# A state-space mixer's loop: keeping Y with a copy, and moving the steps that stand beside the scans

### What is the reference?

```python
x = x + mixer(ctx_1024, _layernorm(x), ...)       # x is 4 x 256 tokens of 256 features
...
# the mixer, for each of 256 channels e, 16 states n, over the 256 tokens of each of 4 sequences
u = silu(conv(in_proj(ctx)))
delta = softplus(dt_proj(x_proj(u)) + b)
state[e, n] = state[e, n] * exp(delta[e] * A[e, n]) + (delta[e] * u[e]) * B[n]
y[e] = sum over n of state[e, n] * C[n]
y = (y + D * u) * silu(z)                          # z = _layernorm(x)
```

### What does the change do?

The edits, all in `mixer_block`:

- Y of the first half is no longer read by the gate product. ACT copies it from PSUM to `yz` at step 18, PE's skip term for the second half waits for that copy (`y_kept`) instead of the gate product, and the gate product runs in place on `yz` in SBUF, at step 19 instead of 16.
- `hstd` and `nmr` of the first norm leave POOL (three operations) and become two on DVE, at step 2.
- Other steps move: DVE's residuals from 19, 21 to 21, 22 (the statistics with the second), `norm_lo` from 24, 27 to 27, 30; PE's transposes of `yz` from 18, 20 to 20, 21, those of `xn` from 22, 25 to 25, 28; ACT's weights from 20, 21, 23 to 20, 22, 27, the last `gate_parts` from 22 to 21; POOL's `gu_low` from 21, 23, 26 to 20, 22, 27, `down_low` from 22, 25, 27 to 21, 24, 30, and the norm's `rstd` and `nmr` from 24 to 23. ACT's `xn` (24) and `norm_hi` (26, 29) stay.

```diff
         def gated_out(dve, h):
-            dve.wait_ge(y_added, DS * (h + 1))
-            if h == 1:
+            if h == 0:
+                dve.wait_ge(y_kept, 1)
+            else:
+                dve.wait_ge(y_added, STEPS)
                 dve.wait_ge(yT, 2)
...
-                y = Y[:, g * HALF:(g + 1) * HALF]
+                y = yz[:, g, :] if h == 0 else Y[:, g * HALF:(g + 1) * HALF]
...
                     if k == DS:
-                        pe.wait_ge(yz_ready, 1)
+                        pe.wait_ge(y_kept, 1)
                         skip(1)
...
-                    if k == DS + 6:
+                    if k == DS + 9:
                         norm_turned(pe, sh, after, 0, 0, TURN)
-                    if k == DS + 9:
+                    if k == DS + 12:
                         pe.wait_ge(after.hi, 1)
...
+                    if k == DS + 2:
+                        act.wait_ge(y_added, DS)
+                        act.activation(yz[:, :, :], Y.rearrange("p (g t) -> p g t", g=G), ACT.Copy).then_inc(y_kept, 1)
...
-                    if k == DS + 8:
+                    if k == DS + 7:
                         pool.wait_ge(after.var, 1)
...
+                    if k == 2:
+                        dve.wait_ge(ln_rstd, 1)
+                        dve.tensor_scalar(hstd[:, :], rstd[:, :], 0.5, None, ALU.mult).then_inc(ln_step, 1)
+                        dve.wait_ge(ln_step, LN_VAR + 1)
+                        dve.scalar_tensor_tensor(nmr[:, :], mv[:, :, 0], -1.0, hstd[:, :], ALU.mult, ALU.mult).then_inc(ln_step, 1)
-                    if k == DS:
+                    if k == DS + 3:
                         gated_out(dve, 0)
```

More of the change, by code:

```diff
@@ L164, in mixer_block @@
         SP_W, SP_T, SP_R, DELTA, DU = (lambda h, n=n: 5 * h + n for n in (1, 2, 3, 4, 5))
-        LN_VAR, LN_SHIFT = 2 * NT + 1, 4
+        LN_VAR, LN_SHIFT = 2 * NT + 1, 2 * NT + 3
         PADS, DA_ZERO = 4, 6
-        GATE_AT = (8, 10, 12, 14, DS, DS + 1, DS + 3, DS + 6)
+        GATE_AT = (8, 10, 12, 14, DS, DS + 1, DS + 3, DS + 5)
         XIN_LATE, XIN_CONV = (1, 2), (3, 4)
@@ L173, in mixer_block @@
             sem(n) for n in ("da_ready", "dbu_ready", "scanned", "c_psum", "hc_ready", "y_added"))
-        yz_ready, yT, x_new = (sem(n) for n in ("yz_ready", "yT", "x_new"))
+        y_kept, yz_ready, yT, x_new = (sem(n) for n in ("y_kept", "yz_ready", "yT", "x_new"))
         STEPS = 2 * DS
@@ L458, in _ @@
                     if k == 8:
-                        act.wait_ge(ln_rstd, LN_SHIFT)
+                        act.wait_ge(ln_step, LN_SHIFT)
                         act.wait_ge(bc_step, BC_ALL(1))
@@ L472, in _ @@
                     if k in (DS + 10, DS + 13):
-                        norm_hi(act, sh, after, 0, (k - DS) // 13, TURN, sh.xT_full)
+                        norm_hi(act, sh, after, 0, (k - DS) // 12, TURN, sh.xT_full)
                 act.preload_act_table_set("silu_and_others")
@@ L479, in _ @@
                 pool.tensor_tensor(rstd[:, :], vare[:, :], sh.mhalf[:, 0:NT], ALU.pow).then_inc(ln_rstd, 1)
[L480 to L485, removed]
                 C_LOW = 4
@@ L539, in _ @@
                             ins.then_inc(z_ready, 1)
[L540 to L543, removed]
-                    if k == DS + 8:
+                    if k in (DS + 4, DS + 6, DS + 11):
+                        sh.weights.gate_up_low(pool, {DS + 4: 0, DS + 6: 1, DS + 11: 2}[k])
+                    if k in (DS + 5, DS + 8, DS + 14):
+                        sh.weights.down_low(pool, {DS + 5: 0, DS + 8: 1, DS + 14: 2}[k])
+                    if k == DS + 7:
                         pool.wait_ge(after.var, 1)
                         pool.tensor_tensor(sh.rstd[:, 0:TPH], sh.vare[:, 0:TPH], sh.mhalf[:, 0:TPH], ALU.pow).then_inc(ln_rstd, 1)
-                        pool.wait_ge(ln_rstd, LN_SHIFT + 1)
+                        pool.wait_ge(ln_rstd, 2)
                         pool.tensor_tensor(sh.nmr[:, 0:TPH], sh.mv[:, 0:TPH, 0], sh.rstd[:, 0:TPH], ALU.mult).then_inc(ln_rstd, 1)
-                        pool.wait_ge(ln_rstd, LN_SHIFT + 2)
+                        pool.wait_ge(ln_rstd, 3)
                         pool.tensor_scalar(sh.nmr[:, 0:TPH], sh.nmr[:, 0:TPH], -1.0, None, ALU.mult).then_inc(after.rstd, 1)
@@ L678, in _ @@
                     weighted(k)
-                    if k == DS:
+                    if k == 2:
[4 more added lines that the diff above has]
+                    if k == DS + 3:
                         gated_out(dve, 0)
-                    if k == DS + 3:
+                    if k == DS + 5:
                         residual(dve, 0)
-                    if k == DS + 5:
+                    if k == DS + 6:
                         residual(dve, 1)
@@ L686, in _ @@
                         norm_statistics(dve, sh, after, 0)
-                    if k in (DS + 8, DS + 11):
-                        norm_lo(dve, sh, after, 0, (k - DS) // 11, TURN)
+                    if k in (DS + 11, DS + 14):
+                        norm_lo(dve, sh, after, 0, (k - DS) // 12, TURN)
     return rest
```

8 lines of the change are left out of this document (4 added, 4 removed).

### What does the profiler show before the change?

How to read it: one execution, slowest core, us unless ns; L and a number is a source line. 1 busy time by engine, 2 the same in 40 slices (tenths; PEclk the granted TensorE clock), 3 DMA queues, 4 the chain that set the end, 5 groups by cost and what they waited for, 6 DMA issues and landing times. The chain is left out here.

```text
span 830.3 us, 12112 instructions
## 1 busy us (share of the span) xinstructions
PE 758.1 (91%) x4322; PEld 624.7 (75%) x4322; DVE 544.8 (66%) x930; ACT 432.4 (52%) x879; POOL 383.8 (46%) x311
## 2 busy tenths in 40 slices
PE   7566766999999989999999999999799999999997
PEld 2222222888888878889889898888678888888886
DVE  6999998743433567878888887887865333333333
ACT  3876652334433346666676676667553433333432
POOL 0699874336755543223322322332233655555552
PEclk9699999999999999999999999999999999999999
DMA  4613000111446101101101020000000434342431
GB/s 138 255 52 139 19 19 1 39 39 34 143 141 195 42 1 39 39 1 40 37 3 39 2 77 1 2 1 20 20 20 22 159 100 124 93 129 91 132 96 51
DMA packets 23262, 53.88 MB, mean 65 GB/s; under 512 B 4057, under 2 KB 6690, under 8 KB 22178
## 3 DMA queue, kind: packets, MB, share of 16 engines
q1 hardware_dynamic: 23040, 52.96, 20.0%
q10 hardware_dynamic: 162, 0.14, 0.0%
HBM read 51.87 MB, written 1.21 MB: 64 GB/s over the span
## 5 line engine op out<-in xcount | busy, mean ns | idle before, releaser
L1163 POOL TENSOR_TENSOR f_h_lo<-f_hid,f_h_hi 128x512 fp32r<-128x512 f32 x84 | 108.8, 1295 | 128.2 <-ACT f_h_hi L1138 127.7
L1254 DVE TENSOR_TENSOR f_su<-f_sg,psum 128x512 f32<-128x512 f32 x72 | 49.5, 687 | 168.4 <-PE psum L111 150.9
L1138 ACT ACTIVATE f_h_hi<-f_hid 128x512 fp32r<-128x512 f32 x84 | 53.1, 632 | 164.0 <-DVE f_hid L1271 145.2
L109 PE MATMUL psum<-xT_hi,w_ring 128*128 128x512 f32 x336 | 133.8, 398 | 1.9 <-ACT f_cT L1129 0.7
L110 PE MATMUL psum<-xT_lo,w_ring 128*128 128x512 f32 x336 | 132.9, 396 | 0.0
L111 PE MATMUL psum<-xT_hi,w_ring 128*128 128x512 f32 x336 | 132.8, 395 | 0.0
L109 PE MATMUL psum<-w_ring,f_h_hi 128*128 128x256 f32 x336 | 95.3, 284 | 1.9 <-POOL f_h_lo L1163 1.2
L1657 POOL TENSOR_TENSOR a_rr<-a_ss,eps 128x8 f32<-128x8 f32 x32 | 6.5, 203 | 194.1 <-DVE a_ss L1696 194.1
L111 PE MATMUL psum<-w_ring,f_h_lo 128*128 128x256 f32 x336 | 94.5, 281 | 0.0
L110 PE MATMUL psum<-w_ring,f_h_hi 128*128 128x256 f32 x336 | 94.2, 280 | 0.0
L1568 ACT ACTIVATE a_p_exp<-psum,a_nmax 128x256 f32<-128x256 f32 x128 | 59.5, 470 | 57.5 <-DVE a_nmax L1711 57.5
(11 more groups left out here) (217 smaller groups left out, 1852.6 us busy)
## 6 DMA issues: line engine op xcount, KB each, us to landing
w_raw<-in_moe SPq DMA_DIRECT2D x42, 384.0 KB, 3.3
m_b_all<-b_rows SPq DMA_DIRECT2D x8, 1024.0 KB, 4.6
f_comb<-scratch SPq DMA_DIRECT2D x60, 128.0 KB, 3.4
a_raw<-in_w_pair SPq DMA_DIRECT2D x8, 768.0 KB, 4.3
f_comb<-scratch SPq DMA_DIRECT2D x12, 224.0 KB, 3.5
f_comb<-scratch SPq DMA_DIRECT2D x12, 192.0 KB, 3.6
f_comb<-scratch SPq DMA_DIRECT2D x12, 160.0 KB, 3.4
f_comb<-scratch SPq DMA_DIRECT2D x12, 96.0 KB, 3.5
```

What stands on the lines that cost most here:

```text
L109: pe.matmul(out, a[0], b[0], start=first, stop=False, skip_group_check=True)
L1138: act.activation(h_hi[:, j % HS, :], hid[:, j % HS, :], ACT.Copy).then_inc(mix.h_hi_s, 1)
L1163: pool.tensor_tensor(h_lo[:, j % HS, :], hid[:, j % HS, :], h_hi[:, j % HS, :], ALU.subtract)\
```

### What were the times without the change?

| | us |
|---|---|
| three runs | 832.21, 834.34, 833.83 |
| median | 833.83 |
| the profiled execution, its own time | 832.21 |
| span of the profiled execution | 830.3 |
| DVE busy in the span | 544.8 (66%) |
| PE busy in the span | 758.1 (91%) |

### What was expected?

VectorE's queue in the mixer was taken to bound the kernel. The terms 3.1 + 2.4 + 4.1 + 5.0 + 0.9 + 5.0 - 0.6 + 0.3 = 20.2 us gave 853.2 us, range 845.5 to 857.5.

### What happened to the run time?

Slower: a run takes 2.4% more time than it did.

| us | before | after |
|---|---|---|
| median of 4 runs each | 833.02 (831.59 to 834.34) | 853.15 (851.42 to 853.73) |
| ratio, 95% interval | | 1.0239 (1.0215 to 1.0263) |
| profiled execution, its span | 832.21, 830.3 | 855.94, 854.1 |
| `weighted(2)` to `weighted(31)`, start to start | 100.02 (41.83 to 141.85) | 121.43 (43.87 to 165.30) |
| from TensorE's first expert matmul to the end of the span | 684.6 | 685.0 |

The account below looks back on a forecast made before the run.

Parts of the forecast that it names:

- What bounds it: Mixer: VectorE's queue is always busy, so a microsecond it gains or waits there is one of the whole kernel.
- Step 1: hstd and nmr on VectorE at step 2: both held by POOL's two dbu, +3.1 us.
- Step 2: Copy of Y on ScalarE and TensorE's earlier skip matmuls: hidden with 2 us to spare, no cost.
- Step 3: Gate product at step 19 with both inputs in SBUF: held twice by POOL, +2.4 us.
- step 7: Loop's end: second norm_lo hidden, -0.6 us; slow TensorE after idling holds the last row of C, +0.3.
- Step 4: POOL's norm at 23 instead of 24: scan(24) waits for dbu(24) behind it, +4.1 us; dbu(25) comes in time.
- Step 5: TensorE's transposes at 25 and 28, norm_hi at 26 and 29: scan(27) and scan(30) wait for decays, +5.0 us each.
- step 6: gu_low(2) at step 27 on POOL: scan(28) waits for dbu(28) behind it, +0.9 us.
- POOL holds nothing back: Rival at hstd/nmr and the gate product: both terms fall to 0.3, 848.0 us; chance 0.16.
- PE is still slow at 25 and 28: Rival: TensorE's slow clock lasts into those transposes, adding 3.4 us, 856.6 us; chance 0.10.
- It gets faster: Rival at TensorE's step 16: the early copy lifts a wait by 1.0; with hidden norm_lo 831.4 us; chance 0.02.
- All behind it as long as before: Sign: the mixer's barrier comes some 20 us later, and every stretch behind it keeps its length.

Follow-up runs that it names:

- a_all_back: After, with hstd and nmr on POOL, gate product at 16 from PSUM, POOL's norm at 24, norm_hi at 28 and 31: 835.72 us against 833.80, 1.0027.
- b_pair_early: Before, with hstd and nmr on VectorE ahead of the loop, where POOL is idle: 834.28 us, 1.0010 of before.
- a_hi_late: After, with ScalarE's two norm_hi at steps 28 and 31 instead of 26 and 29: 842.65 us against 831.75 for before, 1.0135.
- b_offload2: Before, with ScalarE's copy of Y at 18, gate product (19) and both norm_lo (27, 30) on POOL; second measurement: 831.17 us against 833.82, 0.9967.
- a_gate_back: After, with the gate product at step 16 from PSUM and without the copy of Y: 850.62 us against 831.75 for before, 1.0233.
- a_pair_back: After, with hstd and nmr back on POOL: 849.62 us against 831.75 for before, 1.0223.
- a_pool24: After, with POOL's half of the norm at step 24 again, behind dbu(24): 854.05 us against 831.75 for before, 1.0255.
- a_pool24_xn25: After, with POOL's half of the norm at step 24 and ScalarE's xn at 25 behind decays(25): 850.64 us against 833.82 for before, 1.0188.
- b_pair_step2: Before, with hstd and nmr on VectorE behind the product of step 2, nothing else: 836.55 us against 833.80, 1.0034.

### Where the prediction held, and where not

The forecast was 853.2, the measurement 853.15. That close a hit owes much to luck. The loop grew by 21.4 and not by 20.2: one term of 1.7 was missing from the sum, and three others were too large by 0.2 to 0.3 each. The medians, though, differ by 20.1, that is 1.3 less than the loop grew; that difference lies in code that the change leaves alone, and which executions have it isn't shown, as only one of after was profiled. And the base of the forecast, the middle between the profiled time and the median, was free by 0.8 either way.

- **What bounds it** held. A microsecond of VectorE in the mixer is one of the kernel: the loop's length carries 21.4 of the 23.8 us between the spans, and in a_all_back it goes back by 20.2 when all four parts are undone.
- **Step 1** (forecast 3.1) measured 2.88, and 2.89 alone in before. The mechanism is shown by b_pair_early. Its size was set by where the pair falls against POOL's `dbu`: in a_hi_late, where it fell otherwise, it was 2.38. The rule that I had read from the earlier trace rows, that such an operation ends only behind POOL's, has an exception in before (last section).
- **Step 2** (0) held: `decays(19)` had room behind the copy, and in b_offload2, with copy and gate product moved, VectorE has no idle time there.
- **Step 3** (2.4) measured 2.12: two holds, as written. But **its consequence was missed**. I had TensorE's idle time and slow clock in step 7, where I put them at 23, 26 and 29, and did not ask the same of step 20, where the held gate product itself leaves TensorE idle, one step ahead of the transposes on which the residual hangs. That cost 1.74 us more, and a_gate_back, in which TensorE stays at full speed, shows it gone. Its size hangs on when the clock comes back: behind the same idle time of 4.5 us it was 1.10 in a_pair_back and 0.75 in a_hi_late.
- **Step 4** (4.1) measured 4.15. That `dbu(25)` comes in time held as well. What I had not seen is that a second path of 1.7 us, `xn` ahead of `decays(25)`, lies right beneath it (a_pool24); in after it costs nothing.
- **Step 5** (5.0 and 5.0) measured 5.03 and 5.02, **step 6** (0.9) 0.93. a_hi_late takes all three away with one edit, so the 0.9 hangs on the wait ahead of it.
- **Step 7** (-0.3 in all) measured -0.48: TensorE held the last row of C by 0.12 instead of 0.3. In a_pair_back, a_gate_back, a_pool24 and a_pool24_xn25 the same place was 0.75, so this term too goes by the clock of the execution.
- **The rivals.** "POOL holds nothing back" falls by b_pair_step2 and the gate's rows. "PE is still slow at 25 and 28" did not come true in after, where the transposes for both took 0.60 us behind matmuls at full speed (1.88); of its mechanism 0.54 us showed in a_pool24_xn25, and 1.7 at a place that it did not name. "It gets faster" had the right amount for work taken off VectorE only in part: b_offload2 gains 2.4 in the loop, but by moving the products to POOL, not by the early copy.
- **"All behind it as long as before"** held for after (685.0 against 684.6), but not as the rule it was meant to be (last section).

### What carries over to other kernels?

A step that an in-order engine waits in costs what stands behind it in its queue, so a move is priced by the distance between the step and the work it waits for, on every engine in the chain: here two steps of difference between TensorE's transposes and ScalarE's reader were worth 11 us, and one step on POOL 4, of which undoing it gives back only 2.4, because a second wait lies beneath. A small operation with its operands in SBUF took 0.17 us where GpSimd was idle and 2.27 beside its products of 2.35, so look for a place ahead of the loop, or leave it on GpSimd. And after each wait that a change adds, ask who starves meanwhile: here TensorE came back at half its clock behind 4.5 us of idle time and more, at full speed behind 1.2, and the next one that hangs on it can wait once more.

### What was not expected of the hardware?

**The same code behind the barrier took from 682.5 to 690.6 us.** The code is the same there in all the kernels shown. The longest is a_pair_back (from 163.9 to the span's end at 854.5), a_gate_back has 683.4. In the windows of 620 to 660 us, some 455 to 495 behind the barrier, the rows are, for a_pair_back and then for a_gate_back (busy us of PE, PEld, DVE, ACT and POOL, then granted clock, DMA share, GB/s):

```profile
620.00:640.00 20.00, 17.70 (x101) 15.22 (x99) 12.30 (x25) 10.48 (x19) 6.82 (x7) 0.93 0.07 20
640.00:660.00 20.00, 19.63 (x93) 16.98 (x94) 10.49 (x69) 6.66 (x12) 4.67 (x5) 0.79 0.00 1
```

```profile
620.00:640.00 20.00, 17.75 (x112) 15.45 (x111) 12.61 (x27) 11.35 (x19) 7.72 (x7) 0.99 0.07 21
640.00:660.00 20.00, 19.63 (x103) 16.79 (x102) 12.16 (x70) 7.35 (x14) 7.91 (x7) 0.93 0.08 23
```

TensorE is busy for as long in both, and at a lower granted clock it gets less done. So there are places in this program where an execution keeps the full clock or loses it for some microseconds. The executions of one kernel go the same way: of 34 of before, taken beside a_all_back, the seven with a mean granted clock of 0.967 to 0.969 took 837.24 to 839.73 us, the five with 0.979 and more 830.54 to 832.52. That is more than most of the edits are worth: a_pool24 has a loop 1.8 us shorter than after and a ratio that is not lower. Whether the edits ahead of the barrier have a part in it, by what they leave TensorE to do, is open.

**The start varies as well.** In the profiled execution of after TensorE's clock was below full in the convolution (0.85 from 8 to 12 us, and the row of the next four), where in before it was 1.00 in both windows:

```profile
12.00:16.00 4.00, 4.00 (x8) 1.63 (x7) 3.86 (x8) 1.50 (x3) 0.00 (x0) 0.72 0.05 18
```

With it `weighted(2)` came 2 us later, behind code that the change does not touch. The three profiled executions with a clock below full at 8 to 12 us (after, b_pair_step2, b_pair_early) started it at 43.73 to 43.87, the others at 40.89 to 42.63. The clock is not all of it: those others had it full there and still spread by 1.7 us, for which no cause is shown.

**The two engines alternate.** Neither held the other off for longer than one instruction, and POOL's instructions grew by 0.4 us each beside the held gate product. Not every GpSimd instruction holds: in before a cast of a 32x512 tile in SBUF took 0.42 us on VectorE from 20.60 on, beside GpSimd's power operation of 128x8 (19.36 to 21.06), and its twin took 0.42 at 21.03. What makes that operation different isn't shown.
